# The second layer's linear attention and first routing as one unrolled block over four batches

## What was changed

All six rounds become one block without a barrier inside, in which every engine has its instructions for all four batches in a fixed order; TensorE's groups take turns over four pairs of PSUM banks (`in_turn`). The statistics of the first three batches' first norm move into the last batch of the preceding expert stage, on VectorE, with the inverse root computed there by shift and Newton steps. VectorE no longer copies x and no longer makes the normalised rows: ScalarE makes them tile by tile (`normed`) from a shift and a scale. The gate goes into the value weights once for all batches (`vo_gated`, GpSimd), so `vals` is a plain copy and moves to ScalarE; `h_start` becomes a transposition of hT1 on TensorE and a scaled copy on ScalarE; the product for `qT_end` moves to GpSimd. The rows to be sent are hT2 transposed back on TensorE and copied by ScalarE into `h_rows`, and both choices are sent from there, so `h_now` and its copy are gone. In the tail block the row numbers of the second choice are written once the first sends have landed.

```diff
+        def newton(dve, ch, step, inverse, out):
+
+            tt, link = dve.tensor_tensor, ch.link
+            link(tt(step[3], inverse, inverse, ALU.mult))
+            link(tt(step[4], step[3], step[0], ALU.mult))
+            link(dve.tensor_scalar(step[5], step[4], -0.5, 1.5, ALU.mult, ALU.add))
+            link(tt(out, step[5], inverse, ALU.mult))
+
+        def inverse_root(dve, ch, step):
+
+            link = ch.link
+            link(dve.tensor_scalar(step[1].bitcast(U32), step[0].bitcast(U32), 1, None, ALU.logical_shift_right))
+            link(dve.tensor_scalar(step[2].bitcast(U32), step[1].bitcast(U32), -1.0, float(0x5F3759DF), ALU.mult, ALU.add))
+            for _ in range(3):
+                newton(dve, ch, step, step[2], step[2])
+            newton(dve, ch, step, step[2], step[6])
...
+        def norm1_stats(dve, ch, which, first, count):
+
+            for n in range(first, first + count):
+                ch.did(dve.bn_stats(stats1[which][:, n, :], x_all[:, n, :]))
+                if n % 4 == 3:
+                    yield
+            ch.wait()
+            for n in range(first, first + count):
+                ch.did(dve.bn_aggr(mv1[which][:, n, :], stats1[which][:, n, :]))
+                if n % NT == NT - 1:
+                    yield
+            ch.wait()
...
+        def norm1_shift(dve, which, first, count):
+            tiles = slice(first, first + count)
+            return dve.scalar_tensor_tensor(shift1[which][:, tiles], mv1[which][:, tiles, 0], -1.0,
+                                            norm1_steps(which, first, count)[6], ALU.mult, ALU.mult)
...
+                    def norm_for_second():
+
+                        count = (B - 1) * NT
+                        dve.wait_ge(S["f_added"], 2 * (B - 1))
+                        yield from norm1_stats(dve, ch, 0, 0, count)
+                        link(norm1_variance(dve, 0, 0, count))
+                        inverse_root(dve, ch, norm1_steps(0, 0, count))
+                        yield
+                        link(norm1_shift(dve, 0, 0, count))
+
+                    second_norm = norm_for_second()
...
+                        if b == B - 1 and at >= SECOND_AT:
+                            next(second_norm, None)
...
+                READ = {"xT1": "l_hT1", "qT": "l_qT_sb", "vals": "l_vals_sb", "turned1": "l_start", "near": "l_near_sb",
+                        "pairs": "l_states", "y": "l_added", "xT2": "l_hT2", "logits": "l_logit_sb", "turned2": "l_rows",
+                        "counts": "l_counts_sb"}
+                in_turn = [("xT1", 0), ("qT", 0), ("vals", 0), ("turned1", 0), ("xT1", 1)]
+                for b in range(B + 1):
+                    in_turn += [("near", b), ("pairs", b)] if b < B else []
+                    in_turn += [("xT2", b - 1), ("logits", b - 1)] if b else []
+                    in_turn += [("y", b)] if b < B else []
+                    in_turn += [("turned2", b - 1)] if b else []
+                    in_turn += [(w, b + 1) for w in ("qT", "vals", "turned1")] if b + 1 < B else []
+                    in_turn += [("counts", b - 1)] if b else []
+                    in_turn += [("xT1", b + 2)] if b + 2 < B else []
+                DOUBLE = 4
+
+                def double(what, b):
+                    i = 2 * (in_turn.index((what, b)) % DOUBLE)
+                    return ps[:, i:i + 2, :]
...
+                        for i, (what, b) in enumerate(in_turn):
+                            if i >= DOUBLE:
+                                before_what, before_b = in_turn[i - DOUBLE]
+                                pe.wait_ge(S[READ[before_what]], before_b + 1)
+                            if what == "xT1":
+                                pe.wait_ge(S["l_xn1"], b + 1)
+                                turn(what, b, lambda i: rows_n[0][:, i, :]).then_inc(S["l_xT1"], 1)
+                            elif what == "turned1":
+                                turn(what, b, lambda i: hT1[b % 2][:, i * P:(i + 1) * P]).then_inc(S["l_turned1"], 1)
+                            elif what == "xT2":
+                                pe.wait_ge(S["l_xn2"], b + 1)
+                                turn(what, b, lambda i: rows_n[1][:, i, :]).then_inc(S["l_xT2"], 1)
+                            elif what == "turned2":
+                                pe.wait_ge(S["l_hT2"], b + 1)
+                                turn(what, b, lambda i: hT2[:, i * P:(i + 1) * P]).then_inc(S["l_turned2"], 1)
+                            else:
+                                {"qT": qT_of, "vals": vals_of, "near": near_of, "pairs": pairs_of, "y": y_of, "logits": logits_of,
...
+                        def normed(which, b):
+
+                            if which:
+                                act.wait_ge(S["l_norm2"], b + 1)
+                            elif b == B - 1:
+                                act.wait_ge(S["l_norm1"], 1)
+                            if b:
+                                act.wait_ge(S["l_xT2" if which else "l_xT1"], b)
+                            for n in range(NT):
+                                i = b * NT + n
+                                last = act.activation(rows_n[which][:, n, :], x_all[:, i, :], ACT.Identity,
+                                                      bias=shift1[which][:, i:i + 1], scale=root1[which][:, 6, i:i + 1])
...
+                        def copies(b):
+                            act.wait_ge(S["l_qT"], b + 1)
+                            if b >= 2:
+                                act.wait_ge(S["l_near"], b - 1)
+                                act.wait_ge(S["l_end"], b - 1)
+                            act.activation(qT[b % 2][:], flat("qT", b), ACT.Copy).then_inc(S["l_qT_sb"], 1)
+                            act.wait_ge(S["l_vals"], b + 1)
+                            if b >= 2:
+                                act.wait_ge(S["l_y"], b - 1)
+                            act.activation(vals[b % 2][:].rearrange("p n d -> p (n d)"), flat("vals", b), ACT.Copy).then_inc(S["l_vals_sb"], 1)
+                            act.wait_ge(S["l_turned1"], b + 1)
+                            if b:
+                                act.wait_ge(S["l_pairs"], b)
+                            act.activation(h_start[:].rearrange("p n d -> p (n d)"), flat("turned1", b), ACT.Copy, scale=start_powers[:]) \
+                                .then_inc(S["l_start"], 1)
+
+                        def second_rows(b):
+                            normed(1, b)
+                            act.wait_ge(S["l_xT2"], b + 1)
+                            if b:
+                                act.wait_ge(S["l_turned2"], b)
+                            act.activation(hT2[:], flat("xT2", b), ACT.Identity, bias=mod_cols[:, 1, b, 3:4],
+                                           scale=mod_cols[:, 1, b, 4:5]).then_inc(S["l_hT2"], 1)
+                            act.wait_ge(S["l_turned2"], b + 1)
+                            act.wait_ge(S["l_setup"], 1)
+                            act.activation(h_rows[:, tiles_of(b), 0:P], tiled("turned2", b), ACT.Copy).then_inc(S["l_rows"], 1)
+
+                        normed(0, 0)
+                        hT1_of(0)
+                        normed(0, 1)
+                        act.wait_ge(S["l_var1"], 1)
+                        root_of(0, B - 1)
+                        copies(0)
+                        hT1_of(1)
+                        for b in range(B + 1):
+                            if b:
+                                second_rows(b - 1)
+                            if b + 1 < B:
+                                copies(b + 1)
+                            if b < B:
+                                act.wait_ge(S["l_var2"], b + 1)
+                                root_of(1, b)
+                            if b + 2 < B:
+                                normed(0, b + 2)
+                                hT1_of(b + 2)
...
+                        ch.did(dve.memset(scan_ones[:], 1.0))
+                        all_of(norm1_stats(dve, ch, 0, (B - 1) * NT, NT))
+                        norm1_variance(dve, 0, (B - 1) * NT, NT).then_inc(S["l_var1"], 1)
+                        ch.did(dve.memset(ones[:], 1.0))
+                        ch.did(dve.memset(taken[:], 0.0))
+                        dve.wait_ge(S["l_in"], 64)
+                        ch.did(dve.tensor_copy(before[:], before32[:]))
+                        link(dve.tensor_scalar(priority[:], expert_id[:], -1.0, float(E1), ALU.mult, ALU.add))
+                        dve.wait_ge(S["l_std1"], 1)
+                        inverse_of(0, B - 1).then_inc(S["l_norm1"], 1)
+                        for b in range(B + 1):
+                            if b < B:
+                                dve.wait_ge(S["l_near"], b + 1)
+                                if b:
+                                    dve.wait_ge(S["l_y"], b)
```

(136 more changed lines are left out.)

253 lines of the change are left out of this document (109 added, 144 removed).

## The computation

```python
h = _layernorm(x, axis=-1) * (1 + ca) + sa
x = x + ga * _L1_attn_ref(h, Wq, Wk, Wv, Wo, decay_logit, out_scale)
h = _layernorm(x, axis=-1) * (1 + cb) + sb
x = x + gb * _L1_ffn_ref(h, wg, w1, b1, w2, b2)

# _L1_attn_ref: no softmax, so it is computed in chunks with a running state
scores = jnp.einsum('btd,bsd->bts', q, k) * scale      # q = x @ Wq.T, k = x @ Wk.T
scores = scores * (decay ** expo * mask)[None, :, :]   # mask: only s > t
return jnp.einsum('bts,bsd->btd', scores, x @ Wv.T) @ Wo.T * out_scale

# _L1_ffn_ref: 8 experts, the two best of each row, room for 1024 rows in each expert
scores = jax.nn.softmax(xt @ wg, axis=-1)
gates_k, idx_k = jax.lax.top_k(scores, 2)
m = jnp.transpose(masks, (1, 0, 2)).reshape(K * T, E)  # all first choices, then all second ones
loc = jnp.sum((jnp.cumsum(m, axis=0) - 1) * m, axis=-1)  # place of the row in its expert
disp = disp.at[idx_k, loc].add(rows that have a place)
```

## The kernel as it stood

| | before |
|---|---|
| time, median of 3 runs | 1667.26 us (1665.88 to 1668.08) |
| the profiled execution: its time, its span | 1665.16 us, 1663.3 us |
| TensorE busy | 1342.5 us (81%) |
| VectorE busy | 1288.2 us (77%) |
| ScalarE busy | 949.3 us (57%) |
| GpSimd busy | 607.9 us (37%) |
| the rounds of the second layer's attention | 1284 to 1433 us of the span |
| tail block (second choice, sends) | 1433 to 1497 us |
| expert stage | 1497 us to the end |

### Profiler output for the unedited kernel

How to read it: one execution, slowest core, us unless ns; L and a number is a source line. 1 busy time by engine, 2 the same in 40 slices (tenths; PEclk the granted TensorE clock), 3 DMA queues, 4 the chain that set the end, 5 groups by cost and what they waited for, 6 DMA issues and landing times. The chain is left out here.

```text
span 1663.3 us, 21482 instructions
## 1 busy us (share of the span) xinstructions
PE 1342.5 (81%) x7398; PEld 755.3 (45%) x7398; DVE 1288.2 (77%) x2065; ACT 949.3 (57%) x1773; POOL 607.9 (37%) x630
## 2 busy tenths in 40 slices
PE   5798889888888888988899999999997665108970
PEld 4022222222222222222588888888996555106760
DVE  5887888788878888887689789788655797707964
ACT  2157878787877788788655655654554111204652
POOL 4432002400141003333356556555654011562562
PEclk8569999999999999999999999999999877558995
DMA  3110211121112212000000000000000300014115
GB/s 115 48 37 26 77 38 31 30 86 47 48 46 76 68 60 59 21 2 2 1 0 1 1 1 1 1 1 1 1 1 1 106 15 15 34 51 131 41 42 155
DMA packets 65711, 63.02 MB, mean 38 GB/s; under 512 B 8578, under 2 KB 57186, under 8 KB 65218
## 3 DMA queue, kind: packets, MB, share of 16 engines
q1 hardware_dynamic: 60177, 51.74, 10.9%
q0 software_dynamic: 4096, 8.92, 1.5%
q10 hardware_dynamic: 1329, 0.98, 0.2%
HBM read 35.01 MB, written 26.21 MB: 37 GB/s over the span
## 5 line engine op out<-in xcount | busy, mean ns | idle before, releaser
L534 DVE TENSOR_REDUCE row_max<-psum 128x1 f32<-128x1024 f32 x512 | 603.3, 1220 | 107.3 <-PE psum L527 96.0
L827 ACT ACTIVATE prob<-psum 128x512 f32<-128x512 f32 x1024 | 532.5, 609 | 148.6 <-PE psum L1157 148.2
L527 PE MATMUL psum<-k_ops,q_ops 48*128 48x512 bf16 x1024 | 350.4, 405 | 13.4 <-DVE row_max L534 11.1
L1157 PE MATMUL psum<-q_ops,k_ops 51*128 51x512 bf16 x1024 | 305.2, 386 | 48.7 <-ACT prob L827 32.9
L121 POOL TENSOR_TENSOR act_low<-acts,act_high 128x512 fp32r<-128x512 f32 (+1 forms) x200 | 261.0, 1305 | 199.0 <-ACT act_high L1429 198.9
L1188 PE MATMUL psum<-prob,v_ops 128*32 128x512 f32 x2048 | 273.5, 606 | 23.3 <-ACT oT L791 22.6
L1157 PEld LDWEIGHTS psum<-q_ops,k_ops 51*128 51x128 bf16 x1024 | 74.7, 94 | 369.5 <-ACT prob L827 269.7
L1423 ACT ACTIVATE gated<-psum 128x512 f32<-128x512 f32 (+1 forms) x200 | 119.6, 598 | 171.7 <-PE psum L117 170.2
L1499 DVE TENSOR_TENSOR prod<-gated,psum 128x512 f32<-128x512 f32 x176 | 120.8, 687 | 79.4 <-PE psum L117 51.2
L1429 ACT ACTIVATE act_high<-acts 128x512 fp32r<-128x512 f32 (+1 forms) x200 | 125.0, 625 | 31.5 <-DVE acts L1502 31.0
L1502 DVE TENSOR_TENSOR acts<-prod,psum 128x512 f32<-128x512 f32 x176 | 120.9, 687 | 6.0
(11 more groups left out here) (350 smaller groups left out, 2270.5 us busy)
## 6 DMA issues: line engine op xcount, KB each, us to landing
slots<-zeros SPq DMA_DIRECT2D x8, 576.0 KB, 5.0
slots_raw<-slots SPq DMA_DIRECT2D x8, 576.0 KB, 7.9
choice_outs<-zeros SPq DMA_DIRECT2D x8, 512.0 KB, 7.5
expert_raw<-in_w_dram SPq DMA_DIRECT2D x16, 256.0 KB, 5.7
got<-choice_outs SPq DMA_DIRECT2D x8, 512.0 KB, 7.2
k_ops<-k_parts SPq DMA_DIRECT2D x31, 96.0 KB
q_ops<-q_parts SPq DMA_DIRECT2D x31, 96.0 KB
q_parts<-partq SPq DMA_DIRECT2D x18, 128.0 KB
```

Source lines behind the costliest of these rows:

```text
L527: last = pe.matmul(wide_bank(m)[:, c, :], q_ops[u % BUFFERS][rows, p, n * P:(n + 1) * P], k_ops[u % BUFFERS][rows, p, c * BANK:(c + 1) * B ...
L534: dve.tensor_reduce(rows[:, column(i):column(i) + 1], wide_bank(m).rearrange("p a n -> p (a n)"), axis=AX, op=ALU.max).then_inc(S["a_freed ...
L827: act.activation(prob[k % PROBS][:, h, :], ps[:, score_bank(use), :], ACT.Exp).then_inc(S["a_exp"], 1)
L1157: pe.matmul(ps[:, score_bank(use), :], k_ops[u % BUFFERS][rows, p, n * P:(n + 1) * P], q_ops[u % BUFFERS][rows, p, c * BANK:(c + 1) * BANK ...
```

## On the chip

New time over old: 0.9904, so faster.

The changed kernel takes 1651.18 us (median; 1649.69 to 1652.40) against 1667.31 us for the kernel before in the same runs: a ratio of 0.9904, 95% interval 0.9887 to 0.9921, 16.1 us faster.

The account below looks back on a forecast made before the run. The prediction took VectorE as the pace before, and TensorE with an about equally long chain after, at 25 us a batch. Savings of 15 + 3 + 5 - 2 = 21 us gave 1646 us, range 1636 to 1657.

Parts of the forecast that it names:

- VectorE set the pace before: Second layer's attention rounds: VectorE busy 30.0 of 33 us, 29.9 us a batch; the change cuts it to roughly 15 us.
- the pace after the change: Attention batches after the change: TensorE at 24.7 us, with a sum-to-sum chain about as long; taken as 25 us a batch.
- 15 us over three batches: Attention steps up to batch 3: 4.9 us saved on each of three batches, 15 us in all.
- the root of 24 tiles in one piece: First layer's last expert batch: moved statistics mostly hide, but the undivided root may hold TensorE up, 2 us lost.
- Ahead of the first sum: Before batch 0's attention sum: the first norm no longer waits for VectorE and its barriers go, 3 us saved.
- Behind batch 3's sum: After the last attention sum: no wait for sends before the rows, 5 us saved.
- The sends of the tail block: Sends behind the tail, 33.9 us of GpSimd in 54: claimed not to change.
- The way to the other side: Attention batches: clock stays at 0.50, TensorE takes 37.5 us a batch, kernel ends at about 1690 us; slower overall given 0.05.

## Review

### Why the prediction was right, and where its terms were off

**The main cause.** The kernel became 16.1 us faster, and the attention part of the second layer alone 19.4 us, from 154.9 to 135.4. This part is measured from the first layer's last sum to the last batch's places, in five steps: up to the attention's sum of batch 0, on to those of batches 1, 2 and 3, and on to the places of batch 3 (the slot numbers of its rows). Of the 19.4 us, 14.7 lie in the first four steps (122.2 to 107.5 us), and they came from taking work off VectorE. In the middle batch of the kernel before, VectorE was busy 30.0 of 33.0 us, and TensorE waited 11.1 us for it (us in total, times, longest):

```profile
PE psum L1678 <- DVE state L1751: 5.5, 1, 5.5
PE psum L1670 <- DVE vals L1739: 3.4, 1, 3.4
PE psum L1694 <- DVE choice_bf L1784: 2.2, 1, 2.2
```

In the changed kernel VectorE was busy 14.1 of 26.5 us there, and TensorE waited for ScalarE alone. With all of VectorE's work given back, in the new single block, TensorE again waited 9.7 us for VectorE, the first four steps took 123.7 us and the kernel 1665.3 us, against 1667.2 before. The 14.7 us are gone in that run. It restores the amount of the work and one order of it; the two were not tested apart.

The other 4.8 us lie in the last step (32.7 to 27.9 us), and they are not VectorE's work, as that step stayed at 27.7 us with all of the work given back. The kernel before has a wait there that no form of the changed one has, for the sends that read `h_now` before it is overwritten:

```profile
1427.05 0.17 DVE L1764 TENSOR_SCALAR h_now<-spill 128x8 f32<-128x8 f32 x1 [5.01 <-DMA slots<-h_now,to_slot_now]
```

That this wait is the 4.8 us is read from the traces; putting it back alone was not tried. The barriers are worth little: with the block cut into five by barriers, the changed kernel took 1652.7 us against 1651.2 in one block, and its last four steps 2.3 us more. At the old load of VectorE they were not tested alone.

**The gain is not in proportion to the work.** With VectorE busy for 63.7, 91.2 and 118.7 us in the five steps (changed kernel; rows and copies given back; all given back) they took 135.4, 137.6 and 151.4 us. The first 27.5 us of work cost 2.2 us, the second 27.5 cost 13.8. That does not show a threshold of the load, as the place of the work counts too: the first norm's statistics and roots alone, put back on VectorE at the low load, added 9.9 us to its work there and made the five steps 6.7 us longer, 4.0 of them ahead of batch 0.

**The step that was mis-sized: the pace after the change.** That VectorE set the pace before and would fall to about 15 us a batch was right (14.1 us). For the pace after it, the prediction took 25 us a batch, with TensorE full by its work (20.8 us before and two more groups at 1.95 us each, 24.7 us) and the chain from sum to sum about as long, which it did not add up. It saved 15 us over three batches. Measured were 24.9, 26.5 and 27.6 us, 79.0 against 89.9: 10.9 us. Two things were wrong in it. The groups that transpose back cost 1.04 us each, not the 1.95 us of the product that stood for them; TensorE came to 20.7 us in the middle batch. And TensorE is not the pace by its work; it stands in a chain, and pays for its own pauses. TensorE in the middle batch of the changed kernel:

```profile
1344.77 1.04 PE L1666 MATMUL psum<-ident,hT 128*128 128x128 f32 x8
...
1350.31 1.94 PE L1666 MATMUL psum<-ident,rows_n 128*128 128x128 f32 x8 [4.44 <-ACT rows_n L1753]
1352.04 3.62 PE L1686 MATMUL psum<-qT,hT 128*128 128x128 f32 x16
1355.45 2.34 PE L1693 MATMUL psum<-vals,h_start 128*128 128x128 f32 x16
1357.63 1.04 PE L1666 MATMUL psum<-ident,rows_n 128*128 128x128 f32 x8
1360.05 1.92 PE L1711 MATMUL psum<-router,hT 128*128 128x8 f32 x16 [1.39 <-ACT hT L1789]
```

It pauses 4.4 us for ScalarE's rows, and behind the pause the same work takes 1.94 us instead of 1.04, 3.62 instead of 1.95: the granted clock has gone from the full level, 2.4 GHz, to the half one, 1.2 GHz. It rises again before the next transpositions (1.04 us). The products with the router weights are followed by those of the attention's output, from 1361.8 to 1367.1 us, in the middle of which the clock is low once more (0.39 us for a pair of instructions, then 0.64). With the pauses filled by transpositions that nothing reads, the granted clock was 1.00 in the same batch, where it had been 0.81, the group of 3.62 us took 1.95 us, the three batches took 23.8, 23.0 and 24.2 us, and the kernel 1638.7 us. So the slow clock behind the pauses costs the changed kernel about 12 us, of which 7.9 lie in these three batches. With the clock at its full level the middle batch took 23.0 us, less than the 25 us predicted. The clock was no better before the change (0.88, 0.74 and 0.70 in the three steps, 0.79, 0.81 and 0.75 after). The Trainium skill, page "TensorE: Matmul & The Clock Gate", section "What's actually happening", has a hardware monitor that sets this clock by how busy TensorE has been of late; by that rule the trace agrees, 0.81 with the pauses and 1.00 without them.

The pause comes from the order of the groups. The transpositions of the first norm's rows for batch 3 stand on TensorE ahead of the product for the next batch's scores (the group of 3.62 us), and wait for rows that ScalarE begins at 1347.0 us, behind three copies and a square root. Meanwhile VectorE, which added the sum at 1340.6, has its statistics at 1344.4, waits 1.5 us for the counts, places the batch before and only then ends the second norm's root, at 1352.0. ScalarE, which makes the rows of both norms, needs 3.2 us for eight tiles where VectorE took 2.1 us before:

```profile
1346.98 3.18 ACT L1753 ACTIVATE rows_n<-x_all,shift,root 128x128 f32<-128x128 f32 x8
1352.29 1.20 ACT L1765 ACTIVATE hT<-psum,mod_cols 128x1024 f32<-128x1024 f32 x1 [2.12 <-PE psum L1666]
1353.39 3.18 ACT L1753 ACTIVATE rows_n<-x_all,shift,root 128x128 f32<-128x128 f32 x8
```

The second norm's rows, the lower ones, could start at 1352.0, but ScalarE waits in its fixed order for the first norm's transpositions and starts at 1353.4. That another order would gain was not tried.

**The first layer's last batch.** The prediction gave 2 us for the root of 24 tiles in one piece, among statistics that otherwise hide. It was that piece, and 3.0 us. VectorE's timeline, the last tile ahead of it, one of its operations, and the next tile:

```profile
1210.04 0.69 DVE L1476 TENSOR_TENSOR acts<-prod,psum 128x512 f32<-128x512 f32 x1
1210.65 0.42 DVE L266 TENSOR_SCALAR root<-mv 128x24 f32<-128x24 f32 x1
...
1211.96 1.25 DVE L237 TENSOR_SCALAR root<-root 128x24 f32<-128x24 f32 x1
...
1216.06 0.69 DVE L1473 TENSOR_TENSOR prod<-gated,psum 128x512 f32<-128x512 f32 x1
```

One of the operations takes 1.25 us where its like takes 0.18. VectorE gives nothing to the stage for 5.3 us, and TensorE stands still for 2.6 of them. With the piece cut into five, and tiles of the stage's own work between, the stage was as long as before the change (56.7 us against 56.6) and the kernel took 1648.5 us.

**The other terms.** Ahead of the first sum 3 us were predicted and 3.8 measured (32.3 to 28.5 us); with the first norm's statistics put back there this step took 32.5 us, so their going is the gain, and the barrier's share is small. Behind batch 3's sum 5 us were predicted, for the wait for the sends, and 4.8 measured (32.7 to 27.9); the wait of 5.0 us is gone. The sends of the tail block did not change, as predicted; the stretch from the last places to the end took 226.6 us against 226.3. In sum 10.9 + 3.8 + 4.8 - 3.0 = 16.5 us by the trace, where 21 were forecast, and 16.1 us by the medians. The time stayed within the range since one term was 4 us too large and the others were off by 1 us or less. The way to the other side, TensorE at half clock throughout and 37.5 us a batch, did not come: the granted clock was 0.75 to 0.81 in the three batches. Its 1690 us left out the 6 us that the other terms save; with them the sum is about 1684 us.

### What to carry to other kernels

Work taken off an engine pays only down to where the next chain takes over (here 23 to 28 us a batch, with VectorE at 14): sum the new chain link by link, and count TensorE's groups at the clock that its pauses will leave it, not at the rows of a busier stretch. When a stage is cut down to a chain, look at what TensorE does while it waits; filling its pauses with work that nothing reads was worth 12 us here, where the change itself was worth 16. A side job slipped into a full pipeline is better cut into short pieces: in one piece of 5.3 us it cost that pipeline 3.0 us, in five pieces nothing.

### What the runs showed of the hardware

- Two kernels that differ in work that nothing reads: the one that does more is 12 us faster, since the granted clock of TensorE in a middle batch goes from 0.81 to 1.00.
- ScalarE takes 3.18 us for eight 128x128 tiles with a scale and a bias for each row, 398 ns for one, where one pass over 128x1024 out of PSUM takes 1.20 us. The Trainium skill, page "VectorE: DVE Perf Modes", section "The TRN2 errata — SBUF-src ops pay a fixed extra latency per instruction", gives ScalarE 224 cycles and one for each element; an estimate by that page is 352 cycles, at the 1.2 GHz of the same table 293 ns. The trace shows 398 ns, and the measurement decides. By that rule the fixed part dominates in small tiles, and the trace agrees: eight times the elements took three times as long.
- One operation of VectorE on 24 columns took 1.25 us in the middle of a chain of others like it at 0.18 us, and in the block behind three operations on 8 columns took 1.04, 1.59 and 2.22 us where their like take 0.17 us. The runs do not tell why.
- Four more barriers of all engines, placed where the engines meet anyway, made the last four of the five attention steps 2.3 us longer in all; the five together grew by 0.6 us, as the first was shorter.
